# Two layer products at the head of a pair of weight groups, and rank products moved to VectorE

**Trace summary.** One profiled execution on the slowest core, in us unless ns is written; L12 is line 12 of the kernel. 1 busy time (PEld: TensorE's weight loads), 2 busy tenths in 40 slices (PEclk: granted clock), 3 DMA queues, 4 the chain that ended last, 5 costly groups with the idle time before them and its releaser, 6 DMA issues. The chain is left out here.

```text
span 15226.3 us, 303347 instructions
## 1 busy us (share of the span) xinstructions
PE 13089.7 (86%) x89457; PEld 9575.6 (63%) x89457; DVE 12273.2 (81%) x24377; ACT 5807.8 (38%) x12980; POOL 9214.1 (61%) x9516
## 2 busy tenths in 40 slices
PE   7999998999867777777777997997988888988888
PEld 4556565556567777777776776775555555555555
DVE  7888888889877777777776795697778787788886
ACT  2222222222244444444444864764223232232333
POOL 6777777777667777777773001002666676676664
PEclk6565656665655555555555997897667676676766
DMA  1111111111111111111111753652111111111111
GB/s 42 27 27 27 27 27 27 27 27 28 25 21 20 20 20 20 20 20 20 20 20 53 251 202 122 226 202 80 15 15 17 15 17 16 15 17 16 16 16 16
DMA packets 1127468, 699.79 MB, mean 46 GB/s; under 512 B 853602, under 2 KB 1063245, under 8 KB 1126862
## 3 DMA queue, kind: packets, MB, share of 16 engines
q1 hardware_dynamic: 823208, 542.05, 12.6%
q0 software_dynamic: 304160, 156.34, 7.2%
HBM read 681.29 MB, written 16.07 MB: 46 GB/s over the span
## 5 line engine op out<-in xcount | busy, mean ns | idle before, releaser
L587 POOL DMA_INDIRECT weighted_rows<-x_after_convolved,weighted_idx x3140 | 3043.8, 969 | 1630.0 <-issue 895.8
L587 POOL DMA_INDIRECT weighted_rows<-in_x,weighted_idx x3140 | 3112.4, 991 | 1031.3 <-issue 903.8
L893 POOL DMA_INDIRECT coupled_rows<-x_after_weighted,coupled_idx x3125 | 2948.8, 944 | 962.0 <-issue 951.3
L615 PE MATMUL weighted_weights_ps<-weighted_w_out,weighted_hidden 64*128 64x256 f32 x10096 | 2379.4, 597 | 918.3 <-ACT weighted_weights_ps L679 907.1
L904 PE MATMUL coupled_win<-coupled_onehot,coupled_prod 128*125 128x64 f32 x12500 | 2474.5, 389 | 672.9 <-DVE coupled_prod L1097 672.5
L904 PEld LDWEIGHTS coupled_win<-coupled_onehot,coupled_prod 128*125 128x125 f32 x12500 | 2420.6, 304 | 710.5 <-DVE coupled_prod L1097 710.0
L626 PEld LDWEIGHTS weighted_weights_ps<-weighted_onehot,weighted_prod 128*128 128x128 f32 x12560 | 2278.9, 275 | 849.5 <-issue 835.9
L679 ACT ACTIVATE weighted_weights_ps<-weighted_seeds 128x1344 f32<-128x1344 f32 x1262 | 1629.1, 1291 | 2815.3 <-DVE weighted_to_s L762 2753.8
L615 PEld LDWEIGHTS weighted_weights_ps<-weighted_w_out,weighted_hidden 64*128 64x128 f32 x10096 | 1489.6, 283 | 1779.8 <-issue 1671.2
L626 PE MATMUL weighted_weights_ps<-weighted_onehot,weighted_prod 128*128 128x64 f32 x12560 | 2488.3, 369 | 0.0
L754 DVE TENSOR_TENSOR weighted_v_v<-weighted_weights_ps,weighted_scaled 128x320 f32<-128x320 f32 x3768 | 1955.4, 574 | 0.0
(11 more groups left out here) (230 smaller groups left out, 16339.4 us busy)
## 6 DMA issues: line engine op xcount, KB each, us to landing
cells_src<-cell_sources SPq DMA_DIRECT2D x496, 800.0 KB
weighted_feat<-in_ef SPq DMA_DIRECT2D x635, 80.0 KB
weighted_rows<-in_x,weighted_idx POOLq DMA_INDIRECT x3140
weighted_rows<-x_after_convolved,weighted_idx POOLq DMA_INDIRECT x3140
coupled_rows<-x_after_weighted,coupled_idx POOLq DMA_INDIRECT x3125, 2.4
weighted_idx<-in_src_blocks SPq DMA_DIRECT2D x1264, 2.5 KB
weighted_sh<-in_sh SPq DMA_DIRECT2D x1264, 10.0 KB
coupled_sh<-in_sh SPq DMA_DIRECT2D x630, 22.5 KB
```

The source lines that it names most:

```text
L587: pool.indirect_dma_start(rows[s][:, t, :], None, table, bass.IndirectOffsetOnAxis(ap=idx[s][:, t:t + 1].bitcast(U32), axis=0))\
L615: pe.matmul(banks[bank][:, t * WPATHS:(t + 1) * WPATHS], hidden[slot][rows, at:at + P], w_out[rows, :], start=False, stop=True, skip_group ...
L893: pool.indirect_dma_start(rows[s][:, t, :], None, table, bass.IndirectOffsetOnAxis(ap=idx[s][:, t:t + 1].bitcast(U32), axis=0))\
```

**Old kernel.**

| | us |
|---|---|
| median of 3 runs | 15247.66 (15129.05 to 15309.8) |
| the profiled execution | 15228.51, span 15226.3 |

**Reference program.**

```python
# layer 1 (coupled): products of spherical harmonics (1 + 3 + 5 values) with the 32 features of the source node
src = node_irreps[edge_index[0]]
base = einsum('ijk,ei,emj->emk', CG[le, ln, lo], sh[le], feats[ln])     # six combinations
msg[lo] += einsum('io,eik->eok', W[idx], base)
agg = segment_sum(msg, edge_index[1], N)
# layer 3 (weighted, three dense layers per edge):
x = silu(edge_radial @ W1 + b1)
x = silu(x @ W2 + b2)
tpw = x @ W3 + b3                                                     # 4 x 8 x 8 weights per edge
messages = ...products of tpw with h[src] and edge_sh...
agg = segment_sum(messages, dst, n_atoms)
```

**Patch.** Third sweep (only where `deep`): `hidden_pair(b, slot, turn)` issues the second-layer product of block b and, once its features are in, the first-layer product of block b + 1. In the loop TensorE runs two such pairs, for n + 5 and n + 6, at every odd slot, and then the weights and scatter of two blocks (this and the next slot). ScalarE at every odd slot runs the second-layer activation of n + 4 and first-layer of n + 5, the same for n + 5 and n + 6, and then two seeds, n + 3 and n + 4. The prologues are set to match. Where not `deep` the order is as before.

Coupled sweep: `numbers_at_rank` is gone from ScalarE. VectorE makes `at` by two `tensor_tensor` products right after `at_rank`; `src1` and `dst1` move to PSUM (`numbers_ps`).

```diff
+                def weights(b, slot, bank, scattered=None):
+                    mm = weight_mm(b, slot, bank)
+                    if scattered is not None:
+                        mm = scatter(b - BEHIND, scattered, bank)
+                    mm.then_inc(w_ready, 1)
+
+                def hidden_pair(b, slot, turn):
+                    if isinstance(b, int) and b == 0:
+                        hidden_mm(0, 0, 0)
+                    hidden_mm(b, slot, 1)
+                    following = (slot + 1) % SLOTS
+                    pe.wait_ge(fed[following], (turn + (slot + 1) // SLOTS) * 16 + 16)
+                    hidden_mm(b + 1, following, 0)
...
-                            both(n + 4, s, g + 1, n + BEHIND, (s + BEHIND) % SLOTS, (s + BEHIND) % 2, s)
+                            if deep:
+                                if s % PAIR == 1:
+                                    for ahead in (5, 6):
+                                        hidden_pair(n + ahead, (s + ahead) % SLOTS, g + (s + ahead) // SLOTS)
+                                weights(n + BEHIND, (s + BEHIND) % SLOTS, (s + BEHIND) % 2, s)
+                            else:
+                                both(n + 4, s, g + 1, n + BEHIND, (s + BEHIND) % SLOTS, (s + BEHIND) % 2, s)
...
-                        seed(g * SLOTS + s + BEHIND, (s + BEHIND) % 2)
-                        layers(g * SLOTS + s + SLOTS, s)
+                        n = g * SLOTS + s
+                        if not deep:
+                            seed(n + BEHIND, (s + BEHIND) % 2)
+                            layers(n + SLOTS, s)
+                        elif s % PAIR == 1:
+                            for ahead in (4, 5):
+                                layer(n + ahead, (s + ahead) % SLOTS, 1)
+                                layer(n + ahead + 1, (s + ahead + 1) % SLOTS, 0)
+                            for ahead in (3, 4):
+                                seed(n + ahead, (s + ahead) % 2)
...
+        src1, dst1_flat = numbers_ps[:, 3 * P:3 * P + STILES], numbers_ps[:, 3 * P + STILES:3 * P + 2 * STILES]
...
-                def numbers_at_rank(g):
-                    act.wait_ge(rank_ready, g + 1)
-                    dst1_flat = dst1[:, :, :].rearrange("p b t -> p (b t)")
-                    for t in range(STILES):
-                        nc.scalar.activation(at[:, t, 0, :], at_rank[:, t, :], ACT.Copy, scale=src1[:, t:t + 1])
-                        last = nc.scalar.activation(at[:, t, 1, :], at_rank[:, t, :], ACT.Copy,
-                                                    scale=dst1_flat[:, t:t + 1])
-                    last.then_inc(at_ready, 1)
...
                     dve.tensor_tensor(at_rank[:, :, :], k["from0"][:, None, 0:CAP].broadcast_to(tiles),
                                       rank[:, :, None].broadcast_to(tiles), ALU.is_equal).then_inc(rank_ready, 1)
+                    dve.wait_ge(rank_ready, g + 1)
+                    dve.tensor_tensor(at[:, :, 0, :], at_rank[:, :, :], src1[:, :, None].broadcast_to(tiles), ALU.mult)
+                    dve.tensor_tensor(at[:, :, 1, :], at_rank[:, :, :], dst1_flat[:, :, None].broadcast_to(tiles), ALU.mult)\
+                       .then_inc(at_ready, 1)
```

More of the change, by code:

```diff
@@ L633, in both @@
                     hidden_mm(b_h, slot_h, 0)
[L634 to L639, removed]
+                    weights(b_w, slot_w, bank_w, scattered)
                 turns = Turns(pe, k)
@@ L651, in _ @@
                 pe.wait_ge(fed[0], 16)
[L652 to L655, removed]
+                if deep:
+                    for b in range(SLOTS):
+                        hidden_pair(b, b, 0)
+                    for b in range(BEHIND):
+                        if b == PAIR:
+                            hidden_pair(SLOTS, 0, 1)
+                            hidden_pair(SLOTS + 1, 1, 1)
+                        weights(b, b, b % 2)
+                else:
+                    hidden_mm(0, 0, 0)
+                    for b in range(BEHIND):
+                        both(b + 1, b + 1, 0, b, b, b % 2)
                 with pe.Fori(0, turns.passes, 1) as p:
@@ L689, in _ @@
                     seed(b, b)
[L690 to L693, removed]
+                if deep:
+                    layers(0, 0)
+                    for b in range(1, SLOTS + 1):
+                        layers(b, b % SLOTS)
+                    layer(SLOTS + 1, 1, 0)
+                    for b in range(PAIR, 2 * PAIR):
+                        seed(b, b % 2)
+                else:
+                    for b in range(SLOTS):
+                        if b == BEHIND:
+                            seed(b - 1, (b - 1) % 2)
+                        layers(b, b)
                 with turns.flat() as g:
                     for s in range(SLOTS):
-                        seed(g * SLOTS + s + BEHIND, (s + BEHIND) % 2)
-                        layers(g * SLOTS + s + SLOTS, s)
+                        n = g * SLOTS + s
[8 more added lines that the diff above has]
+                                seed(n + ahead, (s + ahead) % 2)
             @block.vector
@@ L817, in coupled_edges @@
         src_i = sb("src_i", [P, STILES], I32)
[L818 removed]
+        src_f, src_row = (sb(n, [P, STILES]) for n in ("src_f", "src_row"))
         same, ahead, before, far = (sb(n, [P, STILES]) for n in ("same", "ahead", "before", "far"))
[L820 removed]
         cell, dst = sb("cell", [BINS, 2, CAP], BF16), sb("dst", [P, CELL_TILES, SAME], BF16)
@@ L1011, in _ @@
                 dve.tensor_copy(same_bin[:, :], k["ident"][0:BINS, 0:BINS]).then_inc(step, 1)
-                dve.memset(src1[:, :], 0.0).then_inc(step, 1)
                 dve.wait_ge(made, 1)
```

14 lines of the change are left out of this document (8 added, 6 removed).

**Effect.** Faster: a run takes 1.6% less time than it did.

The changed kernel takes 14937.52 us (median of 10 runs, 14882.93 to 14970.31), the kernel before on the same chip 15203.59 us (10 runs, 15068.94 to 15309.8). The ratio is 0.9838, with a 95% interval of 0.9802 to 0.9874: 1.6% faster, 266 us. The profiled execution took 14984.55 us (span 14982.4), against 15228.51 before.

The account below looks back on a forecast made before the run. Gathers were taken to bound the first and coupled sweeps, TensorE the third. From 15228.5 us, 440 gained in the third sweep and 220 lost in the coupled one gave 15009, say 15000 us; the forecast's own range was 14900 to 15150.

Parts of the forecast that it names:

- What bounds the kernel: All three edge sweeps: the first and coupled ones sit on their POOL gathers, TensorE holds the third at 4592 us.
- Waits ahead of the weights go, one of 0.72 us comes per pair: Third sweep: 1.06 us gained per pair at half clock, 2.32 at full, against a new 0.72 us wait for `first`.
- second seed's cover: Third sweep: a whole weight group and scatter were to cover the pair's second seed; a seed takes 1.29 us.
- SyncE's feeds and POOL's wait at even blocks are hidden: Third sweep: earlier features cost nothing; POOL, with 12.5 us of work in 16.68 us per pair, idles anyway at half clock.
- The share of full clock stays at 0.34: Third sweep: TensorE keeps its 0.34 share of full clock, giving 6.57 us a block, 4129 us.
- That both gathers and TensorE share the stage: Third sweep: TensorE's 4129 us lies near the gathers' limit, so both hold it; 4150 us taken, a gain of 440.
- Coupled sweep +220 us: Coupled sweep: two added VectorE products, 3.64 us, lengthen each round by 1.77 us, 221 us in 125 rounds.
- the ring: Coupled sweep: chain of waits between VectorE and TensorE each round, from 30.5 to 32.9 us, above the gathers' 31.2.
- Sum: Whole kernel: 15228.5 us less 440 in the third sweep plus 220 in the coupled one, 15009, say 15000 us.
- hidden products: Coupled sweep, rival: the two VectorE products cost nothing, 14790 us in all; chance 0.14.
- small gain: Third sweep, rival: only half-clock blocks gain, 0.17 us each, 61 us together; 15388 us in all; chance 0.10.
- fall of the clock: Third sweep, rival: one long gap per pair drops TensorE to half clock; 15570 us, all at half 16095; chance 0.09.

Follow-up runs that it names:

- the second experiment: Kernel before with only the coupled sweep's part of the change (third sweep in its old order): 15415.62 us, ratio 1.0123 to the kernel before.
- the first: Kernel before with only the third sweep's new order (coupled sweep keeps its ScalarE activations): 14822.61 us, ratio 0.9718 to the kernel before.

**Why the prediction was right, and where it was not.**

The forecast was 15000 us for a kernel at 14937.52, 0.4% off, in the forecast's own range. Point by point:

- *What bounds the kernel.* First and coupled sweep on their gathers, third on TensorE: borne out. Two or three extra products, which add work and raise the clock, bring the third sweep to 4078 us, and one gather less (without pairs) shortens it further.
- *Waits ahead of the weights go, one of 0.72 us comes per pair.* The new wait is 0.71 us, a pair 16.46 us at half clock (forecast 16.68) and 9.15 at full (9.32). The second seed's cover was too simply put: at full clock TensorE reaches a bank that VectorE still reads, and waits, 401.9 us in all. That is slack of TensorE, not a cost, since VectorE and POOL go on.
- *SyncE's feeds and POOL's wait at even blocks are hidden.* Right for the feeds: no wait of TensorE for them appears among the sweep's waits. POOL's wait for L626 went to 69.1 us.
- *The share of full clock stays at 0.34.* This step failed. It came out at 0.56. With the measured periods and share TensorE could do 0.44 / 8.23 + 0.56 / 4.58 = 0.176 blocks per us, 628 in 3573 us, not 4129. TensorE stopped being a limit of the sweep in the mean. The forecast's 4150 came out near because the other limit it named, the first sweep's 4090, stood close to it: the sweep measures 4104, a gain of 488 where 440 was said. That part of the hit was luck: by TensorE's periods and share alone the sweep would have been over 500 us shorter than said (an estimate). The sentence "I do not expect a smaller share" was right in direction, but the sum was made without a larger one.
- *That both gathers and TensorE share the stage.* Half right: in the paired order a second limit at the same place does exist, and it shows as waits for TensorE's weights (the run with four gathers). But TensorE's mean rate, which the forecast took for it, would allow 3700 us there.
- *Coupled sweep +220 us.* The mechanism was right and the ring mis-sized: +167 us by the rounds, and POOL waits 217.3 us for loads, as said. Its four pieces, from the timeline after: 13.70 us from `picked` to block 4's scatter (forecast 13.74), 8.46 to `place` (8.66, the start of `place` overlaps the scatters' end), 2.91 to `in_bin` (2.94), 7.41 to `picked` (7.52). Their sum is 32.48, not 32.9. Two products cost 1.821 + 1.814 us, as said. The Trainium skill ("VectorE: DVE Perf Modes", What auto-detection actually checks) gives a doubled rate only to operands that are all 16-bit with a step of one; the 1600 elements with a float, repeated scale took 1.82 us, as long as L1107, and the trace agrees.
- *Sum.* -440 + 220 = -220 against -488 + 160 + 78 = -250 of the windows. The two misses of the steps (48 too little gain, 60 too much loss) add up to 108 us; the 78 us by which the untouched stage came out longer in this execution hid most of it. By the medians of the two halves alone, -427 and +166 us, the first term was 13 us off and the second 54.
- *Rivals.* The hidden products (14790) fell with the second experiment. The small gain (15388) fell with the first. The fall of the clock did not happen with this change, but its bad end is real: one extra product per block gave 15997 us, near its 16095. Its mechanism, one long gap per pair, is not what the runs showed: the stretch that holds half clock has no gap at all. The Trainium skill ("TensorE: Matmul & The Clock Gate", A second HAM failure mode: psum-queue depth-cycling) ties the swings of the clock to small idle times between groups of products; the kernel before swings with its waits of 0.53 and 1.16 us, which fits, but the run with one filler had no idle time and stayed at 0.50.

What stays open, beside the division of the third sweep's gain, is why one filler holds half clock and two do not. No run separated the amount of work from how it is spread over a block.

**What to carry to other kernels.**

Where a stage is held by TensorE at a mean clock between its levels, the share of full clock is itself a term of the sum: work out the stage at the present share, and also what it would be at others, before quoting a gain; then look for the next limit, which may decide instead. Before building a new order, try two or three dummy products in the wait: here they gave the whole gain of the reordering (ratio 0.9715 against 0.9718), and one gave a loss of 5%, so try several counts. And before moving work to an engine with average room (here 3076 of 3910 us), follow the ring through it: one product of 1.82 us was free, the second cost 1.3, and the version with the changed third sweep and a single product, 14775.06 us, is as fast as any here that computes all, and 1% under the changed kernel.

**What was not expected of the hardware.**

TensorE can be busy without a gap, as far as the profile shows (the ends of products are modelled in it), and stay at the lower clock: 3000.00 of 3000 us busy at 0.50. In the kernel before the clock came back again and again, for 0.34 of the sweep; with one small product in its wait it did so for 0.02 of it, and with two or three for 0.72 and 0.78. With two or three, more work took less time. The longest stretch at half clock differs as much as the share: up to 290 us at a stretch in the kernel before, at most 31 us with two or three products.
